# Scores of the head attention in 32-row tiles of the TensorE array, over keys that are no longer masked

## The chip, the cores and the metric

The kernel runs on all 8 cores of one Trainium2 chip. Each core takes one of 8 sequences of 512 tokens with 128 channels, and computes the whole network for it; the cores exchange nothing. The metric is the device time of the slowest core, in microseconds (us).

## The reference

Four blocks follow one another, each an attention, a layer norm over its sum with x, a feed-forward, and again a layer norm. The attentions 0, 1 and 3 ("head attentions") have 16 heads of 8 channels; attention 2 has one head of 128 and is not touched.

```python
q, k, v = split(x @ W_in + b_in)          # 0 starts with a layer norm; 1 scales by a temperature
q, k = rope(q), rope(k)                    # 0 and 3; 1 adds slope[h] * (k_pos - q_pos) to its scores
scores = einsum('bhqd,bhkd->bhqk', q, k) * scale
scores = where(causal, scores, -inf)       # 1 and 3 only; 0 looks at all 512 keys
ctx = einsum('bhqk,bhkd->bhqd', softmax(scores), v)
x = layernorm(x + ctx @ W_out + b_out)
```

## The kernel before

`attention_phase` (from line 76) runs a head attention on one core; it is called for "a0" (not causal), "a1" (causal, with the position term) and "a3" (causal). The 16 heads go in 4 groups of 4. A head takes 32 of 128 channels of a stacked layout: its 8 channels of q or k as a high part and two low parts, and columns for the shift and the position term. For a group, TensorE (PE) transposes these into PSUM, and ScalarE (ACT) copies them to `qT` and `kT` [128, 512].

The softmax is computed in two passes over the scores:

- The max pass: queries on the partitions, keys along the free dimension. `max_unit` (line 255 through `scores`) fills one of three PSUM banks (`S1`), and VectorE (DVE) takes the maximum over the keys (line 575). When a group is complete, DVE writes the negated maxima, in two parts, into `q_cat` (lines 581 and 583), PE transposes `q_cat` again, and ACT copies the result to `q_shiftT` (line 427).
- The exp pass: keys on the partitions, queries along the free dimension. `exp_unit` fills one of three other banks (`ST`) with scores that now carry the shift, ACT exponentiates them into a ring of 16 tiles `probs` (line 435), and `times_v` (line 304) multiplies them with v in float32, one head to each 32-column tile of the array. A column of ones in v gives the sum.

A matmul of the scores spans all 128 rows of the array, so the other three heads of a group must be zero in one operand: `k_maskT` holds a copy of k for each head, multiplied by `head_mask`. ACT (line 391), GpSimd (POOL, line 465) and for group 0 DVE (line 556) make these 16 tiles of 128x512. In a causal attention a bfloat16 matmul with the identity adds the mask to each diagonal 128x128 block, in both passes (lines 273 and 294).

The order on each engine is written out by hand. PE works in slots: in slot n it issues unit n of the max pass, then unit n - LAG of the exp pass, then, where one is due, the product with v, and the transposes. `a0` has 64 units in a pass, of one 512-column matmul each; `a1` and `a3` have 44, some of which put 2 or 4 short heads into a bank. LAG is 20 in `a0` and 14 in `a1` and `a3`. `keep_clock_up` (line 73) issues matmuls on zeros in stretches where PE would idle.

## Time and profile before

| what | value |
|---|---|
| time, median of 2 runs (range) | 535.3 us (535.19 to 535.41) |
| the profiled execution's own time | 528.41 us |
| its span, slowest core (core 6) | 526.9 us (others 520.8 to 524.3) |
| busy share of the span: PE, DVE, ACT, POOL | 87%, 59%, 53%, 32% |
| granted TensorE clock, core 6, mean | 0.957 |
| `a0` from its first instruction to its last, core 6 | 9.8 to 103.1 us |
| `a1` likewise | 187.8 to 267.5 us |
| `a3` likewise | 364.9 to 442.0 us |

The three phases are 250 of 527 us. Busy time of PE is that of matmuls which overlap one another, with ends that are modelled; the distance from one start to the next says more than a duration. A granted clock of 1.00 is 2.4 GHz, 0.50 is 1.2 GHz. "a_" stands before the tiles of every attention, so lines are told apart by their time.

### The profile page before, as it was taken

The page shows a single profiled execution, that of the slowest core. Times are in us where ns is not written, and L with a number is a line of the kernel's source. Part 1 is how long each engine was busy: PE and PEld are TensorE (multiplying, and loading weights), DVE is VectorE, ACT ScalarE, POOL GpSimd, SP SyncE. Part 2 cuts the span into 40 slices and gives each one's busy share as a digit, 9 for nine tenths or more (in the row PEclk, how much of TensorE's full clock was granted, in tenths as well). Part 3 has the DMA queues.
Part 4 walks back from the last instruction along what each step waited for, and adds up shares of the span by engine and source line. Part 5 has one row for each costly group of instructions (what it writes and reads, how often), then busy time and mean ns, then how long its engine had stood idle before and what let it go on. Part 6 is the DMA issues. An engine that isn't in the chain of part 4 may idle for free. (4 is left out here: it accounts for less than half of the span.)

```text
span 526.9 us, 8596 instructions; the slowest of 8 cores (520.8 to 526.9 us)
## 1 busy us (share of the span) xinstructions
PE 458.7 (87%) x2392; PEld 283.7 (54%) x2392; DVE 308.7 (59%) x628; ACT 277.3 (53%) x503; POOL 168.6 (32%) x140
## 2 busy tenths in 40 slices
PE   6979998798999789999979979887999998569993
PEld 2544443463677547665547735544665554346662
DVE  3588770367999646654152225664775504674984
ACT  1166668266776226656456412461575563845761
POOL 3155000047798203500035000351380000432760
PEclk9899999978999889999999999899999999997997
DMA  4970000000000050000000010000900000000000
GB/s 106 262 235 1 1 2 1 1 1 2 1 1 0 1 197 23 2 1 2 1 0 1 0 45 32 2 1 0 320 1 2 1 1 0 1 2 0 2 1 21
DMA packets 6261, 16.80 MB, mean 32 GB/s; under 512 B 1956, under 2 KB 4656, under 8 KB 5576
## 3 DMA queue, kind: packets, MB, share of 16 engines
q1 hardware_dynamic: 6216, 16.25, 9.8%
q8 instruction: 22, 0.36, 0.3%
q14 instruction: 23, 0.19, 0.1%
HBM read 15.98 MB, written 0.26 MB: 31 GB/s over the span
## 5 line engine op out<-in xcount | busy, mean ns | idle before, releaser
L575 DVE TENSOR_REDUCE a_neg_max<-a_banks 128x1 f32<-128x512 f32 (+3 forms) x152 | 94.9, 659 | 40.0 <-PE a_banks L273 30.0
L435 ACT ACTIVATE a_probs<-a_banks 128x512 f32<-128x512 f32 (+1 forms) x152 | 81.8, 579 | 43.1 <-PE a_banks L294 30.5
L255 PE MATMUL a_banks<-a_k_maskT,a_qT 128*128 128x512 f32 (+3 forms) x192 | 71.2, 410 | 4.3 <-ACT a_qT L397 1.8
L255 PE MATMUL a_banks<-a_q_shiftT,a_k_maskT 128*128 128x512 f32 (+3 forms) x192 | 67.5, 398 | 0.8 <-ACT a_q_shiftT L427 0.7
L255 PEld LDWEIGHTS a_banks<-a_k_maskT,a_qT 128*128 128x128 f32 x192 | 36.5, 194 | 31.1 <-issue 30.0
L480 POOL TENSOR_TENSOR a_rstd<-a_var_eps,neg_half 128x4 f32<-128x4 f32 x3 | 3.1, 1037 | 146.8 <-DVE a_var_eps L63 146.8
L1494 POOL TENSOR_TENSOR m_hid_lo<-m_gelu,m_hid_hi 128x512 fp32r<-128x512 f32 x23 | 32.9, 1448 | 39.7 <-DVE m_hid_hi L1546 22.8
L255 PEld LDWEIGHTS a_banks<-a_q_shiftT,a_k_maskT 128*128 128x128 f32 x192 | 36.7, 196 | 10.3 <-issue 9.2
L304 PE MATMUL a_banks<-a_probs,v_heads 128*32 128x512 f32 (+3 forms) x384 | 40.1, 496 | 0.8 <-ACT a_outT L418 0.7
L73 PE MATMUL a_banks<-zeros 128*128 128x512 bf16 x144 | 38.2, 412 | 2.3 <-PEq L2029 2.3
L465 POOL TENSOR_SCALAR a_k_maskT<-a_kT,head_mask_sb 128x512 fp32r<-128x512 f32 x18 | 27.9, 1565 | 12.1 <-ACT a_kT L395 12.1
L971 POOL TENSOR_TENSOR m_up<-m_gate,m_up 128x512 f32<-128x512 f32 x21 | 29.1, 1387 | 8.0 <-ACT m_gate L952 8.0
L963 POOL TENSOR_TENSOR m_w_lo<-weights,m_w_hi 128x384 fp32r<-128x384 f32 x20 | 25.1, 1266 | 11.3 <-ACT m_w_hi L903 11.3
L1467 ACT ACTIVATE m_gelu<-m_hid_bank,m_b_sb 128x512 f32<-128x512 f32 x32 | 21.7, 683 | 13.5 <-PE m_hid_bank L664 10.5
L662 PE MATMUL m_out_bank<-m_hid_hi,m_w_hi 128*128 128x512 f32 x51 | 21.2, 416 | 8.5 <-POOL m_hid_lo L1494 3.8
L273 PE MATMUL a_banks<-mask_qk_sb,ident_b_sb 128*128 128x128 bf16 x128 | 28.5, 231 | 0.0
L294 PE MATMUL a_banks<-mask_kq_sb,ident_b_sb 128*128 128x128 bf16 x128 | 28.3, 230 | 0.0
L563 DVE RECIPROCAL a_r_sum<-a_banks 128x16 f32<-128x16 f32 x12 | 3.0, 254 | 40.7 <-PE a_banks L219 40.7
L73 PEld LDWEIGHTS a_banks<-zeros 128*128 128x128 bf16 x144 | 14.6, 103 | 18.3 <-issue 7.0
L1004 DVE TENSOR_TENSOR m_hid_lo<-m_up,m_hid_hi 128x512 fp32r<-128x512 f32 x22 | 23.7, 1086 | 0.9 <-ACT m_hid_hi L926 0.9
L391 ACT ACTIVATE a_k_maskT<-a_banks,head_mask_sb 128x512 fp32r<-128x512 f32 x24 | 15.5, 702 | 15.3 <-PE a_banks L219 15.3
L926 ACT ACTIVATE m_hid_hi<-m_up 128x512 fp32r<-128x512 f32 x22 | 13.9, 630 | 14.4 <-PE m_out_bank L664 13.0
(367 smaller groups left out, 1000.6 us busy)
## 6 DMA issues: line engine op xcount, KB each, us to landing
weights<-in_m_w SPq DMA_DIRECT2D x1, 4224.0 KB, 17.2
...
```

The source lines that it names most:

```text
L73: nc.tensor.matmul(bank, const["zeros"][:, 0:P], const["zeros"][:, :], start=True, stop=True)
L255: return nc.tensor.matmul(out, lhs, rhs, start=True, stop=not causal)
L273: m = nc.tensor.matmul(bank[:, t * P:(t + 1) * P], ident_b[:, :], mask_qk[:, :], start=False, stop=True)
L294: m = nc.tensor.matmul(bank[:, 0:P], ident_b[:, :], mask_kq[:, :], start=False, stop=True)
L304: m = nc.tensor.matmul(banks[R * j:R * j + R, ACC, S - lens[kt]:S], v_heads[:, kt, g * HG + j, :], probs[:, (g * NU + u) % RING, i * lens[ ...
L435: nc.scalar.activation(probs[:, n % RING, 0:len(some) * lens[kt]], banks[:, st_bank[n], 0:len(some) * lens[kt]], ACT.Exp, scale=exp_scale) ...
L465: m = nc.gpsimd.tensor_scalar(k_maskT[g][:, j, :], kT[g][:, :], head_mask[:, j:j + 1], None, ALU.mult)
L575: V.tensor_reduce(neg_max[g % 2][:, t, some[0]:some[-1] + 1], banks[:, S1[n % 3], 0:len(some) * k_len[t]].rearrange("p (j k) -> p j k", j= ...
L963: nc.gpsimd.tensor_tensor(w_parts[1][:, k % WRING, :], raw[:, k, :], w_parts[0][:, k % WRING, :], ALU.subtract).then_inc(w_lo_pool, 1)
L971: nc.gpsimd.tensor_tensor(up[k % RING][:, :], gate[k % RING][:, :], up[k % RING][:, :], ALU.mult).then_inc(gated_done, 1)
L1004: V.tensor_tensor(hid[k % HRING][1][:, :], up[k % RING][:, :], hid[k % HRING][0][:, :], ALU.subtract).then_inc(hid_lo, 1)
L1494: nc.gpsimd.tensor_tensor(lo[:, :], gelu[i][:, :], hi[:, :], ALU.subtract).then_inc(lo_by_pool, 1)
```

## The change

- The scores: a matmul takes only the 32 rows of its head (`rows_of(j)`, `tile_position=(R * j, 0)`) from `qT` and `kT`, which are now both rounded. `k_maskT`, `head_mask` and everything that makes them are gone. The exp pass takes the heads of a group turned by two (`head_of`), so that neighbouring matmuls of the two passes lie in different rows of the array.
- The segments: the work is cut into 8 segments, (group, first query tile 0 or 2), with maxima, shift and transposes for two query tiles at a time. In the exp pass a bank holds two blocks of up to 256 queries for two key tiles instead of one of up to 512. `a0` keeps 64 fills of a bank per pass, `a1` and `a3` have 48 instead of 44. LAG is 12 everywhere.
- The causal masks: in the max pass DVE adds the mask to the diagonal blocks in PSUM (`mask_diagonal`), one fill ahead of the maxima (`take_maxima`). In the exp pass nothing is added; POOL zeroes what is above the diagonal in `probs` (`affine_select`). Group 0 of `a1` is the exception: there PE still adds the mask, in the exp pass only.
- The shift: DVE writes each maximum straight into `q_cat`; k carries -1 in that column.
- The end of an attention: the last group comes back in two halves, and the output projection and the statistics of the layer norm go in halves too. Five idle matmuls become three, twice.
- The start of the program: the load of `head_mask` is gone, and DVE waits for two loads instead of three before the first barrier. The load of the second mask is gone as well.

```diff
-        lens = [S - P * kt if causal else S for kt in range(NT)]
...
-        def units(width):
-            per_bank = {t: min(HG, S // width(t)) for t in range(NT)}
-            return [(t, list(range(j, j + per_bank[t]))) for t in range(NT) for j in range(0, HG, per_bank[t])]
...
-        LAG = NU + (3 if causal else 4)
-        SHIFT_AT = 1
...
+        SEGS = [(g, t0) for g in range(NG) for t0 in (0, 2)]
+        WIDE = 2 * P
+        def max_fills(t0):
+            if not causal:
+                return [[(t0, 0, S)], [(t0 + 1, 0, S)]]
+            return [[(0, 0, P), (1, P, 2 * P)]] if t0 == 0 else [[(2, 0, 3 * P)], [(3, 0, S)]]
+        def exp_fills(t0):
+            if not causal:
+                return [[(kt, i * WIDE, t0 * P) for i, kt in enumerate(pair)] for pair in ((0, 1), (2, 3))]
+            if t0 == 0:
+                return [[(0, 0, 0), (1, WIDE, P)]]
+            return [[(0, 0, WIDE), (1, WIDE, WIDE)], [(2, 0, WIDE), (3, WIDE, 3 * P)]]
+        MAX = [(i, f, j) for i, (_, t0) in enumerate(SEGS) for f in range(len(max_fills(t0))) for j in range(HG)]
+        EXP = [(i, f, j) for i, (_, t0) in enumerate(SEGS) for f in range(len(exp_fills(t0))) for j in range(HG)]
+        CHUNKS = [(i, f) for i, (_, t0) in enumerate(SEGS) for f in range(len(exp_fills(t0)))]
+        NF = len(MAX)
...
+        SHIFT_AT = 2
+        LAG = 12
+        TURNED = 2
         TRANSPOSE_AT = (4, 7, 9)
 
-        MASKS_HERE = (2, 3, 2, 1)
+        def head_of(j):
+            return (j + TURNED) % HG
...
-        qT = [sb(f"qT{g}", [P, S], F32R) for g in range(NG)]
-        kT = [sb(f"kT{g}", [P, S]) for g in range(NG)]
-        k_maskT = [sb(f"k_maskT{g}", [P, HG, S], F32R) for g in range(NG)]
-        q_shiftT = [sb(f"q_shiftT{i}", [P, S], F32R) for i in range(2)]
+        qT, kT, q_shiftT = ([sb(f"{n}{g}", [P, S], F32R) for g in range(NG)] for n in ("qT", "kT", "q_shiftT"))
...
+        def cleared_by_pool(i, f):
+            return on_diagonal(i, f) and not masked_by_pe(i, f)
+        CLEARED = [n for n, (i, f, _) in enumerate(EXP) if cleared_by_pool(i, f)]
+        def diagonal_blocks(bank):
+            return bank.rearrange("p (b q) -> p b q", b=2)[:, :, 0:P]
...
+            def rows_of(j):
+                return slice(R * j, R * (j + 1))
+            def max_fill(n):
+                i, f, j = MAX[n]
+                g, t0 = SEGS[i]
+                if f == 0 and j == 0 and t0 == 0:
                     pe.wait_ge(qT_ready, g + 1)
-                    pe.wait_ge(k_masked, g + 1)
-                    pe.wait_ge(some_masked, g + 1)
+                    pe.wait_ge(*((kT_ready, g) if g else (first_kT_ready, 1)))
...
                 if n >= len(S1):
                     pe.wait_ge(max_done, n - len(S1) + 1)
-                for i, j in enumerate(some):
-                    at = i * k_len[t]
-                    bank = banks[:, S1[n % 3], at:at + k_len[t]]
-                    m = scores(bank, j, False, g, qT[g], slice(t * P, (t + 1) * P), slice(0, k_len[t]))
-                    if causal:
-                        m = nc.tensor.matmul(bank[:, t * P:(t + 1) * P], ident_b[:, :], mask_qk[:, :],
-                                             start=False, stop=True)
+                for t, at, keys in max_fills(t0)[f]:
+                    m = nc.tensor.matmul(banks[:, S1[n % 3], at:at + keys], qT[g][rows_of(j), t * P:(t + 1) * P],
+                                         kT[g][rows_of(j), 0:keys], start=True, stop=True, tile_position=(R * j, 0))
                 m.then_inc(s1_psum, 1)
...
+            def exp_fill(n):
+                i, f, j = EXP[n]
+                g, t0 = SEGS[i]
+                j = head_of(j)
+                if n == EXP_START[i]:
+                    pe.wait_ge(qs_ready, i + 1)
+                if n == 0:
                     pe.wait_ge(qT_ready, NG)
-                for i, j in enumerate(some):
-                    at = i * lens[kt]
-                    bank = banks[:, st_bank[n], at:at + lens[kt]]
-                    m = scores(bank, j, True, g, q_shiftT[g % 2], slice(S - lens[kt], S), slice(kt * P, (kt + 1) * P))
-                    if causal:
-                        m = nc.tensor.matmul(bank[:, 0:P], ident_b[:, :], mask_kq[:, :], start=False, stop=True)
+                    pe.wait_ge(kT_ready, NG - 1)
+                if n >= len(ST):
+                    pe.wait_ge(exp_done, n - len(ST) + 1)
+                on_pe = masked_by_pe(i, f)
+                for kt, at, col in exp_fills(t0)[f]:
+                    width = queries(t0, col)
+                    m = nc.tensor.matmul(banks[:, ST[n % 3], at:at + width], kT[g][rows_of(j), kt * P:(kt + 1) * P],
+                                         q_shiftT[g][rows_of(j), col:col + width], start=True,
+                                         stop=not on_pe, tile_position=(R * j, 0))
+                    if on_pe:
+                        m = nc.tensor.matmul(banks[:, ST[n % 3], at:at + P], mask_qk[:, :], ident_b[:, :], start=False,
+                                             stop=True)
                 m.then_inc(st_psum, 1)
...
+            def times_v(c):
+                i, f = CHUNKS[c]
+                g, t0 = SEGS[i]
+                pe.wait_ge(exp_done, LAST_EXP[c] + 1)
+                if cleared_by_pool(i, f):
+                    pe.wait_ge(cleared, CLEARED.index(LAST_EXP[c]) + 1)
...
+                for kt, at, col in exp_fills(t0)[f]:
+                    for j in range(HG):
+                        slot = (LAST_EXP[c] - HG + 1 + (j - TURNED) % HG) % RING
+                        m = nc.tensor.matmul(banks[R * j:R * j + R, ACC, col:col + queries(t0, col)],
+                                             v_heads[:, kt, g * HG + j, :],
+                                             probs[:, slot, at:at + queries(t0, col)],
+                                             start=(kt == 0), stop=(kt == last_kt), tile_position=(0, R * j))
                 m.then_inc(pv_done, 1)
...
-                        into_turn([outT[:, t * P:(t + 1) * P] for t in range(NT)], out_psum, (heads_ready, g + 1))
-            keep_clock_up(nc, banks[:, IDLE_BANK, :], const, 5)
-            pe.wait_ge(heads_ready, NG)
-            transposes(HT_BANK, [heads[:, t, :] for t in range(NT)], hT_psum)
...
             def out_of_psum(g):
-                act.wait_ge(kT_psum, g + 1)
-                for j in range(MASKS_HERE[g]):
-                    m = nc.scalar.activation(k_maskT[g][:, j, :], banks[:, K_BANK[g], :], ACT.Copy,
-                                             scale=head_mask[:, j:j + 1])
-                m.then_inc(some_masked, 1)
                 if g:
+                    act.wait_ge(kT_psum, g + 1)
                     nc.scalar.activation(kT[g][:, :], banks[:, K_BANK[g], :], ACT.Copy).then_inc(kT_ready, 1)
...
-            for g in range(1, NG):
-                pool.wait_ge(kT_ready, g)
-                for j in range(MASKS_HERE[g], HG):
-                    m = nc.gpsimd.tensor_scalar(k_maskT[g][:, j, :], kT[g][:, :], head_mask[:, j:j + 1], None, ALU.mult)
-                m.then_inc(k_masked, 1)
 
...
+            for n in CLEARED:
+                both = diagonal_blocks(probs[:, n % RING, :])
+                pool.wait_ge(exp_done, n + 1)
+                nc.gpsimd.affine_select(both, both, pattern=[[0, 2], [1, P]], compare_op=ALU.is_ge, fill=0.0, base=0,
+                                        channel_multiplier=-1).then_inc(cleared, 1)
...
-            dve.wait_ge(k_copy_psum, 1)
-            for j in range(MASKS_HERE[0], HG):
-                m = V.tensor_scalar(k_maskT[0][:, j, :], banks[:, K_COPY_BANK, :], head_mask[:, j:j + 1], None, ALU.mult)
-            m.then_inc(k_masked, 1)
...
+            dve.wait_ge(kT_psum, 1)
+            V.tensor_copy(kT[0][:, :], banks[:, K_BANK[0], :]).then_inc(first_kT_ready, 1)
...
+            def mask_diagonal(n):
+                i, f, _ = MAX[n]
+                t0 = SEGS[i][1]
+                _, at, keys = max_fills(t0)[f][-1]
+                last = at + keys
+                if t0 == 0:
+                    blocks = diagonal_blocks(banks[:, S1[n % 3], :])
+                    mask = mask_qk[:, :].unsqueeze(1).to_broadcast([P, 2, P])
+                else:
+                    blocks, mask = banks[:, S1[n % 3], last - P:last], mask_qk[:, :]
+                V.tensor_tensor(blocks, blocks, mask, ALU.add).then_inc(masked, 1)
+            def take_maxima(n):
+                i, f, j = MAX[n]
+                g, t0 = SEGS[i]
+                if causal:
+                    dve.wait_ge(masked, n + 1)
+                for t, at, keys in max_fills(t0)[f]:
+                    m = V.tensor_reduce(q_cat[:, t, g * HG + j, SHIFT:SHIFT + 1], banks[:, S1[n % 3], at:at + keys], AX.X,
+                                        ALU.max)
+                m.then_inc(max_done, 1)
...
+            for n in range(NF):
                 dve.wait_ge(s1_psum, n + 1)
-                V.tensor_reduce(neg_max[g % 2][:, t, some[0]:some[-1] + 1],
-                                banks[:, S1[n % 3], 0:len(some) * k_len[t]].rearrange("p (j k) -> p j k", j=len(some)),
-                                AX.X, ALU.max, negate=True).then_inc(max_done, 1)
-                if u == NU - 1:
-                    dve.drain()
-                    shift = q_cat[:, :, heads_of(g), SHIFT:SHIFT + 2]
-                    V.tensor_copy(shift[:, :, :, 0].bitcast(F32R), neg_max[g % 2][:, :, :])
-                    dve.drain()
-                    V.tensor_tensor(shift[:, :, :, 1], neg_max[g % 2][:, :, :], shift[:, :, :, 0],
...
+                if not causal:
+                    take_maxima(n)
+                else:
+                    mask_diagonal(n)
+                    if n:
+                        take_maxima(n - 1)
+                    if n == NF - 1:
+                        take_maxima(n)
+                for p in range(len(PIECES)):
+                    if n == back_slot[p] + 1:
+                        heads_out(p)
...
+            for half in range(2):
+                for t in (2 * half, 2 * half + 1):
+                    dve.wait_ge(y_psum, t + 1)
+                    V.tensor_tensor(y[:, t, :], banks[:, Y_BANKS[t], 0:D], x_plus_bias[:, t, :], ALU.add)
+                dve.drain()
+                for t in (2 * half, 2 * half + 1):
+                    V.bn_stats(stats[:, t, :], y[:, t, :])
...
-                sp.dma_start(const["head_mask"][:, :], I["head_mask"]).then_inc(loaded, 16)
...
-                dve.wait_ge(loaded, 3 * 16)
+                dve.wait_ge(loaded, 2 * 16)
...
-                nc.gpsimd.memset(k_cat[:, :, :, SHIFT:SHIFT + 2], 1.0)
+                nc.gpsimd.memset(k_cat[:, :, :, SHIFT:SHIFT + 2], -1.0)
```

How this moves the instructions, on three engines. On PE, in the steady part of `a1`, before (L255 is a score matmul: with `a_qT` of the max pass, with `a_q_shiftT` of the exp pass; L273 and L294 add the masks, L304 multiplies with v):

```order
L255 MATMUL a_banks<-a_k_maskT,a_qT 128x384
L273 MATMUL a_banks<-mask_qk_sb,ident_b_sb 128x128
L255 MATMUL a_banks<-a_q_shiftT,a_k_maskT 128x512
L294 MATMUL a_banks<-mask_kq_sb,ident_b_sb 128x128
L255 MATMUL a_banks<-a_k_maskT,a_qT 128x384
L273 MATMUL a_banks<-mask_qk_sb,ident_b_sb 128x128
L255 MATMUL a_banks<-a_q_shiftT,a_k_maskT 128x512
L294 MATMUL a_banks<-mask_kq_sb,ident_b_sb 128x128
L304 MATMUL a_banks<-a_probs,v_heads 32x256 x4
```

And after, in the same part (L292 max pass, L310 exp pass, L333 product with v, L247 a transpose):

```order
L292 MATMUL a_banks<-a_kT,a_qT 128x384
L310 MATMUL a_banks<-a_q_shiftT,a_kT 128x256 x2
L292 MATMUL a_banks<-a_kT,a_qT 128x384
L310 MATMUL a_banks<-a_q_shiftT,a_kT 128x256 x2
L292 MATMUL a_banks<-a_kT,a_qT 128x384
L247 MATMUL a_banks<-ident_sb,q_cat 128x128 x2
L310 MATMUL a_banks<-a_q_shiftT,a_kT 128x256 x2
L292 MATMUL a_banks<-a_kT,a_qT 128x384
L310 MATMUL a_banks<-a_q_shiftT,a_kT 128x256 x2
L333 MATMUL a_banks<-a_probs,v_heads 32x256 x4
L333 MATMUL a_banks<-a_probs,v_heads 32x128 x4
L292 MATMUL a_banks<-a_kT,a_qT 128x512
```

The mask matmuls are gone, a matmul of the exp pass is at most 256 columns wide, and the products with v come once in four slots, with two key tiles each.

On DVE, one group of `a1` before, from its first maximum to its shift:

```order
L575 TENSOR_REDUCE a_neg_max<-a_banks 128x4
L575 TENSOR_REDUCE a_neg_max<-a_banks 128x2 x2
L575 TENSOR_REDUCE a_neg_max<-a_banks 128x1 x8
L581 CAST q_cat<-a_neg_max 128x4x4
L583 TENSOR_TENSOR q_cat<-a_neg_max,q_cat 128x4x4
```

And a part of a group after (L632 adds the mask, L640 takes a maximum):

```order
L640 TENSOR_REDUCE q_cat<-a_banks 128x1 x2
L632 TENSOR_TENSOR a_banks<-a_banks,mask_qk_sb 128x2x128
L640 TENSOR_REDUCE q_cat<-a_banks 128x1 x2
L632 TENSOR_TENSOR a_banks<-a_banks,mask_qk_sb 128x128
L640 TENSOR_REDUCE q_cat<-a_banks 128x1 x2
L632 TENSOR_TENSOR a_banks<-a_banks,mask_qk_sb 128x128
L640 TENSOR_REDUCE q_cat<-a_banks 128x1
L632 TENSOR_TENSOR a_banks<-a_banks,mask_qk_sb 128x128
L640 TENSOR_REDUCE q_cat<-a_banks 128x1
```

Eleven instructions of a group became twelve additions and sixteen maxima, and the two that wrote the shift are gone.

On POOL, in `a1` before:

```order
L459 TENSOR_TENSOR q_cat<-a_qk_rot,q_cat 128x4x12x8
L459 TENSOR_TENSOR k_cat<-a_qk_rot,k_cat 128x4x12x8
L465 TENSOR_SCALAR a_k_maskT<-a_kT,head_mask_sb 128x512 x6
L474 TENSOR_TENSOR a_x_plus_bias<-x_sb,a_b_out 128x512
```

And after:

```order
L512 TENSOR_TENSOR q_cat<-a_qk_rot,q_cat 128x4x12x8
L512 TENSOR_TENSOR k_cat<-a_qk_rot,k_cat 128x4x12x8
L522 TENSOR_TENSOR a_x_plus_bias<-x_sb,a_b_out 128x512
L531 AFFINE_SELECT a_probs<-a_probs 128x2x128 x24
```

The six masked copies of k are gone, and 24 selections (32 in `a3`) stand behind `x_plus_bias`, in the order of the exponentials.

## Rows read from the trace of the kernel before

**Rows 1.** Stretches, core 6: length, busy of PE PEld DVE ACT POOL, PEclk, DMA, GB/s
```profile
27.90:78.80 50.90, 46.52 (x233) 24.79 (x233) 42.31 (x74) 33.74 (x64) 14.73 (x13) 1.00 0.16 53
78.80:92.10 13.30, 11.53 (x67) 4.82 (x67) 0.92 (x4) 11.42 (x23) 0.00 (x0) 1.00 0.00 1
92.10:103.10 11.00, 9.08 (x55) 4.59 (x52) 4.05 (x19) 1.22 (x3) 1.04 (x1) 1.00 0.01 1
201.50:245.30 43.80, 42.45 (x327) 28.36 (x327) 28.78 (x52) 26.37 (x50) 12.53 (x9) 1.00 0.01 1
245.30:256.70 11.40, 10.56 (x92) 6.48 (x94) 1.00 (x5) 8.21 (x17) 0.00 (x0) 1.00 0.01 1
```

**Rows 2.** Waits from 205 to 245 us: who waited for whom, total us, times, longest
```profile
DVE a_neg_max L575 <- PE a_banks L273: 12.9, 20, 1.5
```

**Rows 3.** Timeline of PE in the second attention: start us, us, instruction
```profile
216.10 0.47 PE L255 MATMUL a_banks<-a_k_maskT,a_qT 128*128 128x512 f32 x1
...
216.46 0.42 PE L255 MATMUL a_banks<-a_q_shiftT,a_k_maskT 128*128 128x384 f32 x1
216.72 0.23 PE L294 MATMUL a_banks<-mask_kq_sb,ident_b_sb 128*128 128x128 bf16 x1
216.88 1.06 PE L304 MATMUL a_banks<-a_probs,v_heads 128*32 128x512 f32 x8
217.88 0.50 PE L255 MATMUL a_banks<-a_k_maskT,a_qT 128*128 128x512 f32 x1
```

**Rows 4.** Timeline of PE in the first attention
```profile
54.08 0.39 PE L255 MATMUL a_banks<-a_q_shiftT,a_k_maskT 128*128 128x512 f32 x1
54.31 0.40 PE L255 MATMUL a_banks<-a_k_maskT,a_qT 128*128 128x512 f32 x1
```

**Rows 5.** Timeline of DVE in both attentions
```profile
28.45 3.08 DVE L575 TENSOR_REDUCE a_neg_max<-a_banks 128x1 f32<-128x512 f32 x5 [1.81 <-PE a_banks L255]
...
233.11 0.25 DVE L563 RECIPROCAL a_r_sum<-a_banks 128x16 f32<-128x16 f32 x1
233.43 0.29 DVE L565 TENSOR_TENSOR a_qk_tmp<-a_banks,a_r_sum 128x128 f32<-128x128 f32 x1
233.64 0.68 DVE L575 TENSOR_REDUCE a_neg_max<-a_banks 128x2 f32<-128x512 f32 x1
```

**Rows 6.** Groups by line and shape, 201.5 to 245.3 us: busy us, mean ns, idle before
```profile
L465 POOL TENSOR_SCALAR a_k_maskT<-a_kT,head_mask_sb 128x512 fp32r<-128x512 f32 x6 | 9.3, 1566 | 4.1 <-ACT a_kT L395 4.1
L575 DVE TENSOR_REDUCE a_neg_max<-a_banks 128x1 f32<-128x384 f32 x16 | 8.7, 555 | 6.4 <-PE a_banks L273 6.0
L435 ACT ACTIVATE a_probs<-a_banks 128x384 f32<-128x384 f32 x12 | 5.7, 494 | 4.6 <-PE a_banks L294 4.4
```

**Rows 7.** The start of the program: SP, PE and DVE in the timeline
```profile
4.75 0.43 SPq L2041 DMA_DIRECT2D head_mask_sb<-in_head_mask  x1
...
1.87 5.62 PE L73 MATMUL idle_bank<-zeros 128*128 128x512 bf16 x13 [1.87 <-DVE zeros L2045]
...
9.81 0.29 DVE L487 BATCH_NORM_STATS2 a_stats<-x_sb 128x6 f32<-128x128 f32 x1 [5.50 <-PEq L2029]
```

**Rows 8.** Stretches of core 7, then two of its matmuls there
```profile
36.00:38.50 2.50, 1.99 (x5) 0.74 (x4) 2.50 (x5) 1.53 (x3) 2.50 (x2) 0.99 0.54 230
38.50:45.20 6.70, 5.59 (x16) 4.37 (x16) 5.61 (x11) 2.42 (x5) 6.55 (x6) 0.50 0.00 0
...
42.73 0.63 PE L255 MATMUL a_banks<-a_q_shiftT,a_k_maskT 128*128 128x512 f32 x1
43.16 0.63 PE L255 MATMUL a_banks<-a_k_maskT,a_qT 128*128 128x512 f32 x1
```

**Rows 9.** Stretches of core 3, then one group of PE in the first
```profile
348.00:350.60 2.60, 2.60 (x11) 1.11 (x11) 2.42 (x4) 1.11 (x2) 0.58 (x2) 1.00 0.00 0
350.60:353.50 2.90, 2.83 (x7) 1.55 (x7) 2.76 (x4) 1.22 (x3) 2.63 (x2) 0.51 0.01 3
...
L1140 PE MATMUL m_u_bank<-m_coefT_hi,m_pick 8*128 8x512 f32 x2 | 0.9, 444 | 0.0
```

More of the change, by code:

```diff
@@ L312, in _ @@
                 pe.wait_ge(x_in_ready, 1)
-            transposes(X_BANK, [x_in[:, t, :] for t in range(NT)], xT_psum)
+            transposes(X_BANK, [(t, x_in[:, t, :]) for t in range(NT)], xT_psum)
             keep_clock_up(nc, banks[:, IDLE_BANK, :], const, 3)
@@ L339, in _, with output_rows, times_w_out @@
             keep_clock_up(nc, banks[:, IDLE_BANK, :], const, 6)
-            for slot in range(LAG + back_at[-1] + 1):
-                if slot < NG * NU:
-                    max_unit(slot)
+            def output_rows(half):
+                some = (2 * half, 2 * half + 1)
+                pe.wait_ge(heads_ready, NG + half)
+                if half == 0:
+                    pe.wait_ge(max_done, NF)
+                transposes(HT_BANK, [(t, heads[:, t, :]) for t in some], hT_psum)
+            def times_w_out(half):
+                pe.wait_ge(hT_ready, half + 1)
+                if half:
+                    pe.wait_ge(exp_done, NF)
+                for t in (2 * half, 2 * half + 1):
+                    nc.tensor.matmul(banks[:, Y_BANKS[t], 0:D], headsT[:, t * P:(t + 1) * P], w_out[:, :],
+                                     start=True, stop=True).then_inc(y_psum, 1)
@@ L361, in _ @@
[L361 to L367 removed]
+                if slot in SHIFTS_AT:
+                    i = SHIFTS_AT.index(slot)
+                    g, t0 = SEGS[i]
+                    pe.wait_ge(max_done, MAX_END[i])
+                    into_turn(stacked(q_cat, g, (t0, t0 + 1)), qs_psum, (qs_ready, i + 1))
```

230 lines of the change are left out of this document (104 added, 126 removed).

## The prediction

> **What bounds the kernel now.** I read the stretches of each attention first, then the waits, then the timelines. In the loop of `a1` PE is busy 42.5 of 43.8 us while DVE has 28.8 and ACT 26.4 [rows 1]; DVE's idle time ends with PE's mask matmul [rows 2]. So the causal loops are PE's. The reader should see there what a slot is made of: a 512-column score with its mask takes 0.36 us from start to start, and a 384-column one 0.30 (0.26 and 0.04), so 0.66 us for a slot of both passes; the product with v holds the scores up from 216.72 to 217.88, 1.1 us without the mask [rows 3]. In `a0` a score matmul of 512 columns takes 0.23 us [rows 4]; four slots are 8 x 0.23 + 1.1 = 2.95 us, 47 us for 64 slots, against a loop of 50.9 [rows 1]. DVE could go faster: five maxima over 512 in 3.08 us, the last one 0.68, is 0.60 each [rows 5], 38 us for 64. Behind each loop stands a stretch in which only the exp pass is left, 13.3 us for 20 units in `a0` and 11.4 for 14 in `a1`, and then an end of 11.0 us [rows 1]. `a3` repeats `a1` (43.8, 11.5 and 10.7 us), so its terms are taken from the same rows.
>
> **The start of the program.** DVE has stood idle for 5.50 us at 9.81, PE has ended its idle matmuls at 1.87 + 5.62 = 7.49, and the last load was issued at 4.75 [rows 7]: the barrier waits for `head_mask`. Without that load PE is last, and 0.4 us for the barrier gives 7.9. **-1.9 us.** What hides behind it is the load of `a0`'s own parameters, which was issued earlier; if that is late, up to 1.9 come back.
>
> **Before each loop.** Gone are ACT's masked copies (0.71 each [rows 6], two in group 0), DVE's two and four transposes. PE's first score then waits for one copy on DVE, one on ACT and the six idle matmuls. I take 0.9 us in each of three attentions, between 0 (the idle matmuls hide it) and 1.4 (two copies). POOL loses 6 x 1.57 = 9.4 us [rows 6], off the path. **-2.7 us.**
>
> **The loop of a0.** DVE becomes the slowest: 64 x 0.60 = 38.4 us, and heads brought back at 0.53 us each (reciprocal to next maximum, 233.11 to 233.64 [rows 5]), 3 x 0.53 = 1.6. PE's slot is at most as before: one matmul of 512 and two of 256, 0.47 us, plus 1.1 in every fourth. That is 0.75 a slot, more than DVE's 0.60, unless matmuls in different rows overlap. No row shows overlap between row tiles; column tiles do overlap: eight passes of 512 columns start and end within 1.06 us [rows 3], when one after another at 0.21 or more they would need 1.7. So a slot of scores lies between 0.24 (the two passes side by side) and 0.47; I take 0.30. With three banks ahead, a 1.1 us product leaves DVE short by about 0.3 us in each of 15: 4.5. Add 2 for transposes and 1.5 for a stretch at the low clock at the beginning (below). 38.4 + 1.6 + 4.5 + 2 + 1.5 = 48.0 against 50.9: **-2.9**, between -8 (no stalls) and 0 (no overlap).
>
> The Trainium skill (TensorE: Matmul & The Clock Gate, Part 3) gives a speedup of 3.07 for four row tiles with 32 rows and 512 columns. By that my estimate for the scores of a slot would be 0.47 / 3.07 = 0.15 us; the trace before cannot confirm it.
>
> **The loops of a1 and a3.** PE loses the mask matmuls (0.06 to 0.13 us each: 0.36 - 0.23, and 0.30 less 0.18 to 0.24 for 384 columns), but DVE gains them. An addition over 128 elements takes 0.21 (233.43 to 233.64 [rows 5]), a maximum over 384 0.60 - (0.68 - 0.555) = 0.47 [rows 5, 6], and 256 elements lie between 0.21 and 0.60, in proportion 0.34. A head is (0.34 + 0.21 + 0.34) + (0.21 + 0.47) + (0.21 + 0.60) = 2.38 us, a group 9.5, the phase 38.1, with heads 40.2. Before, DVE had 28.8 [rows 1]. The maxima of a fill now come one fill later, so of three banks only one is ahead: PE has one step of 0.68 to 0.89 us to answer, and a lone 512-column score takes 0.50 [rows 3]. In a slot with a product with v (12 per phase, 1.0 us each) DVE is short by about 0.45: 5.4 us. The low clock at the beginning: 1. In `a1` PE's masks in group 0 are 16, each with a change from a 32-row tile to the full array and back. Changes of this kind show before and after the product: 0.16 instead of 0.04 before it, 0.10 more than the 0.43 of its last pass behind it [rows 3], so about 0.2 a pair, 3 us of PE, of which 1 reaches DVE. Loop of `a1` 47.6, of `a3` 46.6, against 43.8: **+3.8 and +2.8**, between -3.6 (DVE alone) and +9.
>
> **Behind the loops.** 12 units are left instead of 20 and 14. In `a0` each is 0.24 + 1.1 / 4 = 0.52 on PE: 6.2 us, I take 6.7 instead of 13.3. In `a1` and `a3` 0.24 + 0.25: 6.0, taken as 6.4 instead of 11.4. **-6.6, -5.0, -5.0.** The halved ends overlap transposes, projection and statistics: **-0.7** in each of three, between 0 and -1.5.
>
> **Sum.** -1.9 - 2.7 - 2.9 + 3.8 + 2.8 - 6.6 - 10.0 - 2.1 = -19.6 us. The profiled execution took 528.4 us (span 526.9), so its like would take 508.8. The median of the runs is 535.3, 6.9 above it; I take the same gain from it: **516 us**. Everything outside the three attentions is the same code.
>
> **Rival 1, slower: the clock.** When the engine that paces is DVE, PE pauses. On core 7 between 36.0 and 38.5 us DVE takes a 512-column maximum after another without a gap, PE has one full-height score for each and nothing else, and behind it the clock is 0.50 up to 45.2, with matmuls 0.43 apart instead of 0.23 [rows 8, 4]. Height counts too: on core 3 PE is busy 2.60 of 2.60 us, six of eleven matmuls with only 8 rows (0.44 us each), and yet the next stretch is at 0.51 [rows 9]. A 32-row score stands between 8 and 128 rows. In `a1` and `a3` the full-array work that is left is the product with v, 2.9 us of a group of 11.7, and transposes. If the 1.2 GHz level then holds, a product takes 2.0 us, an answer to DVE 0.75, and four slots with one product become about 4.7 us: the product 2.0 and the scores around it 0.45 each, in which DVE, with one bank ahead, waits. Twelve times 4.7 is 56.5 us a loop; 12.7 more than before, 1.2 less behind it and 0.9 less ahead: +11 each instead of -2.8 and -3.8. `a0` keeps most of its gain, -10, because its two banks ahead let PE catch up. Sum -10 + 22 + 1 = +13: **548 us**. It decides from the point where PE's share of tall work in the causal loops no longer holds the clock. For it: rows 8 and 9. Against it: nothing but the products and transposes shows what a 32-row tile counts, and two tiles at once fill half of the array. The Trainium skill (TensorE: Matmul & The Clock Gate, Part 1) says that throttled is the default and activity releases it; the two stretches agree.
>
> **Rival 2, no change: POOL's selections, or a clock that comes and goes.** No row shows a selection. Bounds: 0.3 us for 256 elements in place, as for a DVE addition over 256 (0.34 [rows 5]), and 1.57, as for a POOL pass over 512 [rows 6]. I take 0.8, half of the latter by size, and 8 of them hide in a group of 11.7 us. At 1.57, four take 6.3 us and end 4.1 us after the last exponential, where PE comes for them after four slots, 2.9 us; PE waits 1.2 us twice a group, 7 of 8 times in full for DVE too: 9 us a phase, -19.6 + 18: **534 us**. A clock that is low in half of the causal loops gives the same: half way between 516 and 548 is 532.
>
> **Rival 3: row tiles do not overlap**, so the change does not do that part. The slot of `a0` is 0.75 at the high clock, its loop 50 instead of 48, the causal groups still DVE's: -16, **519 us**. It is a faster case at the high clock; at the low one it makes rival 1 worse, beyond my range.
>
> **Numbers.** Forecast and rival 3: 0.57 (of which 0.07 below 504: a loop without stalls gives -31). Rival 2: 0.17. Rival 1: 0.26, of which half, with `a0` low too or without overlap, above 550. So the time is **516 us**; 504 to 550 leaves out two in ten; the forecast's own range is 504 to 524. Faster than 524.6, the 2% that a measurement of this kernel can tell from no change: 0.56; within: 0.18; slower than 546.0: 0.26.
>
> **What would show it.** In the profile after: `a0` starts at 7.9 us; its maxima back to back but for the products, about 0.7 us apart; in `a1` DVE busier than PE; score matmuls of neighbouring slots starting less than 0.2 us apart (overlap); between last maximum and last exponential 6 to 7 us; and PEclk 1.0 in all loops but their first few us. The prediction is wrong if PEclk is 0.5 in the loops of `a1` and `a3`, if PE waits for POOL at the product, or if DVE's idle time in the causal loops is far above 6 us.

## The result, and the profile after

The changed kernel takes **583.8 us** (median, 579.4 to 596.2) against 535.1 before: 1.104 times as long, 95% interval 1.093 to 1.114. The ratios here and below compare only executions in which neither die was slowed down, so they are not quite those of the medians. Forecast were 516 us, with a range of 504 to 550. The profiled execution spans 585.3 us, before 526.9. Its slowest core is core 3. From its page: busy time of PE, the row of PEclk in 40 slices, and the costliest groups (busy us, mean ns of one | idle time before, and what ended it):

```profile
PE 505.8 (86%) x2512; PEld 304.8 (52%) x2512; DVE 331.2 (57%) x743; ACT 269.2 (46%) x505; POOL 162.0 (28%) x177
PEclk9855555698999886555579999778755555889997
L640 DVE TENSOR_REDUCE q_cat<-a_banks 128x1 f32<-128x512 f32 (+2 forms) x192 | 98.9, 548 | 34.9 <-PE a_banks L292 34.9
L292 PE MATMUL a_banks<-a_kT,a_qT 32*128 32x512 f32 (+3 forms) x192 | 84.5, 627 | 26.6 <-DVE q_cat L640 26.5
L632 DVE TENSOR_TENSOR a_banks<-a_banks,mask_qk_sb 128x128 f32<-128x128 f32 (+1 forms) x96 | 32.5, 340 | 50.2 <-PE a_banks L292 50.1
L531 POOL TENSOR_SCALAR_AFFINE_SELECT a_probs<-a_probs 128x256 f32<-128x256 f32 x56 | 22.2, 407 | 123.5 <-ACT a_probs L487 123.5
```

The three runs of fives in PEclk are the three loops. The stretches of core 3 answer to [rows 1] (length, busy time and count of PE, PEld, DVE, ACT, POOL, PEclk, DMA share, GB/s):

```profile
25.40:29.60 4.20, 2.99 (x17) 1.75 (x16) 3.08 (x5) 1.95 (x5) 3.58 (x4) 1.00 0.95 298
29.60:100.50 70.90, 66.15 (x395) 37.09 (x394) 37.84 (x63) 34.75 (x67) 1.58 (x3) 0.50 0.07 24
100.50:112.30 11.80, 10.56 (x76) 5.35 (x76) 0.63 (x4) 7.46 (x16) 0.00 (x0) 0.64 0.01 1
...
224.20:286.50 62.30, 54.49 (x307) 30.87 (x307) 37.01 (x103) 23.84 (x50) 6.34 (x16) 0.50 0.00 1
...
422.20:481.80 59.60, 50.02 (x304) 29.75 (x303) 38.20 (x108) 24.75 (x51) 10.30 (x25) 0.50 0.03 11
```

Stage by stage, as in [rows 1]: a loop goes from the first score to the last maximum, "behind the loop" from there to the last exponential, and the end from there to the last write of the attention.

| stage | before | after | change | forecast |
|---|---|---|---|---|
| up to `a0`'s first score | 27.9 | 25.4 | -2.5 | -2.8 |
| loop of `a0` | 50.9 | 75.1 | **+24.2** | -2.9 |
| loop of `a1` | 43.8 | 67.3 | **+23.5** | +3.8 |
| loop of `a3` | 43.8 | 62.8 | **+19.0** | +2.8 |
| behind the loops | 13.3, 11.4, 11.5 | 11.8, 11.1, 11.0 | -2.3 | -16.6 |
| the three ends | 11.0, 10.8, 10.7 | 10.0, 10.2, 10.5 | -1.8 | -2.1 |
| ahead of `a1`'s and `a3`'s first scores | 13.7, 11.1 | 12.6, 11.2 | -1.0 | -1.8 |
| all other phases | 267.0 | 266.3 | -0.7 | 0 |

So 67 us were lost in the loops, and the clock is at its lower level (1.2 GHz) in them but for the first 3 to 5 us.

What a step costs there is in PE's timeline of `a0` (start, duration, instruction):

```profile
61.77 1.94 PE L333 MATMUL a_banks<-a_probs,v_heads 128*32 128x256 f32 x16
63.63 0.79 PE L292 MATMUL a_banks<-a_kT,a_qT 32*128 32x512 f32 x1
63.64 0.79 PE L310 MATMUL a_banks<-a_q_shiftT,a_kT 32*128 32x256 f32 x2
64.36 1.11 PE L247 MATMUL a_banks<-ident_sb,a_outT 128*128 128x128 f32 x4
```

The scores of two heads start side by side (a few ns apart), so the tiles do overlap. But the product holds PE for 1.9 us, and behind the pair stand transposes that wait until the pair is through; the next scores start at 65.40. So in 3.6 us DVE gets one score. Core 5 lets one compare, since there the clock came back in the middle of `a0`:

```profile
40.00:64.00 24.00, 21.94 (x141) 11.64 (x141) 10.68 (x18) 11.27 (x22) 0.00 (x0) 0.50 0.00 1
68.00:88.00 20.00, 17.49 (x179) 10.19 (x177) 15.21 (x26) 14.29 (x28) 0.00 (x0) 1.00 0.01 2
```

DVE's maxima come every 1.27 us around the first stretch (18 of them, 43.5 to 65.0) and every 0.86 in the second (23, 68.5 to 87.5). The kernel before needs 0.81 (52 of them on core 6, 35.1 to 76.6). The clock is the larger part, but even at 2.4 GHz this kernel's slot is no faster than before.

### The profile page after: what moved, and what is told of

The parts are those of the page before. It is cut to its first block and busy times, and to the rows that moved or that the text cites. A ratio compares the mean times of both kernels' runs of the same rounds, so it can differ in the third digit from the quotient of the medians.

```text
span 585.3 us, 9210 instructions; the slowest of 8 cores (568.0 to 585.3 us)
## 1 busy us (share of the span) xinstructions
PE 505.8 (86%) x2512; PEld 304.8 (52%) x2512; DVE 331.2 (57%) x743; ACT 269.2 (46%) x505; POOL 162.0 (28%) x177
## 5 line engine op out<-in xcount | busy, mean ns | idle before, releaser
L640 DVE TENSOR_REDUCE q_cat<-a_banks 128x1 f32<-128x512 f32 (+2 forms) x192 | 98.9, 548 | 34.9 <-PE a_banks L292 34.9
L292 PE MATMUL a_banks<-a_kT,a_qT 32*128 32x512 f32 (+3 forms) x192 | 84.5, 627 | 26.6 <-DVE q_cat L640 26.5
L310 PE MATMUL a_banks<-a_q_shiftT,a_kT 32*128 32x256 f32 (+1 forms) x320 | 78.2, 463 | 2.7 <-ACT a_probs L487 2.6
L292 PEld LDWEIGHTS a_banks<-a_kT,a_qT 32*128 32x128 f32 x192 | 39.3, 278 | 60.6 <-issue 59.5
L333 PE MATMUL a_banks<-a_probs,v_heads 128*32 128x256 f32 (+1 forms) x640 | 68.8, 578 | 0.3 <-ACT a_probs L487 0.3
L310 PEld LDWEIGHTS a_banks<-a_q_shiftT,a_kT 32*128 32x128 f32 x320 | 52.9, 303 | 17.9 <-issue 16.9
L632 DVE TENSOR_TENSOR a_banks<-a_banks,mask_qk_sb 128x128 f32<-128x128 f32 (+1 forms) x96 | 32.5, 340 | 50.2 <-PE a_banks L292 50.1
L531 POOL TENSOR_SCALAR_AFFINE_SELECT a_probs<-a_probs 128x256 f32<-128x256 f32 x56 | 22.2, 407 | 123.5 <-ACT a_probs L487 123.5
L333 PEld LDWEIGHTS a_banks<-a_probs,v_heads 128*32 128x32 f32 x640 | 23.7, 156 | 26.1 <-issue 24.5
L1037 POOL TENSOR_TENSOR m_w_lo<-weights,m_w_hi 128x384 fp32r<-128x384 f32 x20 | 25.5, 1282 | 11.8 <-ACT m_w_hi L977 11.8
L247 PE MATMUL a_banks<-ident_sb,q_cat 128*128 128x128 f32 x96 | 27.0, 404 | 0.6 <-DVE q_cat L640 0.6
L616 DVE RECIPROCAL a_r_sum<-a_banks 128x16 f32<-128x16 f32 (+1 forms) x15 | 3.5, 234 | 40.8 <-PE a_banks L247 40.8
L73 PEld LDWEIGHTS a_banks<-zeros 128*128 128x128 bf16 x132 | 13.7, 106 | 15.0 <-issue 8.1
```

Source lines behind the costliest of these rows:

```text
L73: nc.tensor.matmul(bank, const["zeros"][:, 0:P], const["zeros"][:, :], start=True, stop=True)
L247: m = nc.tensor.transpose(by_tile(bank)[:, t, :], tile, ident[:, :])
L292: m = nc.tensor.matmul(banks[:, S1[n % 3], at:at + keys], qT[g][rows_of(j), t * P:(t + 1) * P], kT[g][rows_of(j), 0:keys], start=True, sto ...
L310: m = nc.tensor.matmul(banks[:, ST[n % 3], at:at + width], kT[g][rows_of(j), kt * P:(kt + 1) * P], q_shiftT[g][rows_of(j), col:col + width ...
L333: m = nc.tensor.matmul(banks[R * j:R * j + R, ACC, col:col + queries(t0, col)], v_heads[:, kt, g * HG + j, :], probs[:, slot, at:at + quer ...
L632: V.tensor_tensor(blocks, blocks, mask, ALU.add).then_inc(masked, 1)
```

## The experiments

Theory 1: 32-row scores do not hold 2.4 GHz, and the rest follows. Theory 2: DVE and PE are coupled too tightly (masks on DVE, maxima one fill later), at any clock. Below, a loop is from DVE's first maximum to its last: before 50.3, 42.7 and 42.7 us (core 6), the changed kernel 74.5, 66.1 and 61.4 (core 3; `a1` is 66.0 and `a3` 60.9 on core 0).

**short_a0: the row tile alone.** On the kernel before, for `a0`:

```
-                k, q = k_maskT[g][:, j, k_at], q_src[:, q_at]
+                rows = slice(0, P) if causal else slice(R * j, R * (j + 1))
+                k, q = k_maskT[g][rows, j, k_at], q_src[rows, q_at]
...
-                return nc.tensor.matmul(out, lhs, rhs, start=True, stop=not causal)
+                return nc.tensor.matmul(out, lhs, rhs, start=True, stop=not causal,
+                                        tile_position=None if causal else (R * j, 0))
```

> The kernel before, and in a0 alone the scores as 32-row tiles: each head's rows of the same masked k and of q. All copies, masks, banks, maxima and the order stay; a1 and a3 are untouched. This is the row tile alone. Theory 1 (clock): PEclk 0.5 through the loop of a0, which grows from 50.9 us to 65 to 75; the whole at 550 to 560. Theory 2 (coupling): the clock stays at 1.0 and a0's loop is 45 to 51 us, the whole at 528 to 536. If row tiles did not overlap and the clock fell, a0's loop would be 80 or more.

554.8 us, 1.042 (1.026 to 1.058). `a0`'s loop is 70.6, the others 42.7. The later part of `a0`'s loop, in the kernel before (core 6) and then here (core 0), and a piece of PE's timeline:

```profile
39.00:78.80 39.80, 37.21 (x191) 19.15 (x191) 32.34 (x58) 26.09 (x49) 8.03 (x8) 1.00 0.00 1
```

```profile
39.00:97.40 58.40, 51.77 (x191) 19.30 (x191) 32.69 (x58) 26.56 (x49) 6.82 (x8) 0.50 0.00 1
60.09 0.81 PE L256 MATMUL a_banks<-a_k_maskT,a_qT 32*128 32x512 f32 x3
60.69 0.64 PE L256 MATMUL a_banks<-a_q_shiftT,a_k_maskT 32*128 32x512 f32 x3
61.83 0.76 PE L256 MATMUL a_banks<-a_k_maskT,a_qT 32*128 32x512 f32 x1 [0.51 <-DVE a_neg_max L577]
```

Same order, the same number of instructions on PE, DVE and ACT, 39.8 us at 1.00 before and 58.4 at 0.50 here. PE's pauses hardly differ: it is busy 37.2 of 39.8 us and 51.8 of 58.4. Three scores run side by side (their starts are 13 ns apart), then PE has to wait for DVE's banks. This is what theory 1 says.

**tall: the row tile undone.** The changed kernel with `k_maskT[g][:, j, ...]` and all 128 rows in both passes, the masked copies as before, `head_mask` set by memsets:

> The changed kernel with the scores at full height again (k masked by head, its copies made as in the kernel before, the head mask set by memsets and not loaded); segments, masks on DVE, selections on GpSimd, 12 slots between the passes and halved ends stay. This undoes the row tiles alone. Theory 1 (clock): PEclk 1.0 in the loops, a0 at 50 us, the causal loops at 46 to 52, behind the loops the 7 us that were forecast; together 515 to 532 us. Theory 2 (coupling): a0 recovers, but the causal loops stay above 58 us and the whole above 545.

520.1 us, 0.978 (0.965 to 0.991). Core 7, the three loops:

```profile
27.70:80.70 53.00, 49.60 (x409) 36.24 (x407) 41.06 (x68) 37.32 (x75) 14.35 (x12) 0.97 0.11 39
...
194.60:241.70 47.10, 40.47 (x324) 31.39 (x324) 39.41 (x115) 28.31 (x59) 18.33 (x25) 0.93 0.00 1
...
367.00:415.80 48.80, 40.38 (x308) 31.08 (x308) 39.45 (x115) 28.11 (x58) 21.30 (x33) 0.90 0.04 12
```

The clock is back for most of the loops, with the same masks on DVE; the stretches behind the loops take 8.7, 7.1 and 7.0 us. The row tiles cost the change 64 us. Theory 2's bounds (over 545, causal loops over 58) fail. All three loops are still longer than in the kernel before (50.3, 42.7, 42.7), so what is gained lies outside them; the interval does not say whether the gain over the kernel before is more than 2%.

**rows64: how tall?** As tall, with `pair_of(j)` (64 rows) for the rows:

> The full-height variant (run tall, 520.1 us) with every score as a tile of 64 rows: the two heads' rows of the masked k, half of them zero, so the result stays the same and two tiles can run side by side instead of four. It asks how tall a score must be. If 64 rows hold the clock, the loops are 50 to 56, 47 and 50 us and the whole 518 to 545. If 64 rows lose it as 32 do (PEclk 0.5 in the loops), the loops are at least those of the changed kernel (75, 66 and 61), with less side by side: 575 to 620.

566.9 us, 1.061 (1.051 to 1.072): between the two ranges that I had expected. On core 6:

```profile
27.70:83.20 55.50, 50.14 (x408) 30.56 (x407) 40.81 (x68) 38.60 (x76) 14.40 (x12) 0.91 0.11 40
201.70:270.70 69.00, 62.37 (x321) 37.61 (x322) 40.40 (x115) 28.37 (x57) 18.30 (x25) 0.52 0.00 1
```

64 rows mostly hold the clock in `a0` (0.80 to 0.91 over the cores) and lose most of it in the causal loops (0.52 to 0.74).

**max_tall_exp_short: half of the scores short.** As tall, with `rows_of(j)` in the exp pass:

> The full-height variant, with the scores of the exp pass alone as 32-row tiles (the same rows of the masked k), those of the max pass at full height: half of the score work short. It also loses overlap, since a full-height score runs beside nothing, and changes the shape twice a slot, 0.1 us each. Theory 1 as a matter of dose: the clock goes to 0.5 in a good part of the loops, which lie between those of tall (52, 47, 50) and those of the changed kernel (75, 67, 63); the whole at 540 to 575. If only loops with nothing but short scores lose the clock, PEclk stays at 1.0 and the whole is 520 to 535.

650.2 us, 1.213 (1.202 to 1.224): outside what I expected of either. The loops are 110, 78 and 73 us, PEclk 0.54 to 0.55 (core 0). PE's timeline in `a0`:

```profile
101.61 0.80 PE L300 MATMUL a_banks<-a_k_maskT,a_qT 128*128 128x512 f32 x1
102.33 0.79 PE L318 MATMUL a_banks<-a_q_shiftT,a_k_maskT 32*128 32x256 f32 x2
103.06 0.80 PE L300 MATMUL a_banks<-a_k_maskT,a_qT 128*128 128x512 f32 x1
```

A slot takes 1.45 us of PE without a gap. A full-height score of 512 columns is followed by the next full-height one after 0.43 us at this clock [rows 8], by a short one only after 0.72. The change into the short shape costs about 0.3 us at 1.2 GHz, where I had taken 0.1 from [rows 3] at 2.4. The Trainium skill (TensorEngine Tiling, Key Properties) says that a change of tiling mode drains TensorE; the trace agrees.

**idle512: keep the clock up.** The changed kernel, with an idle matmul ahead of each score of the max pass (and of the last 12 of the exp pass):

```
+                keep_clock_up(nc, banks[:, S1[n % 3], 0:512], const, 1)
```

> The changed kernel, with one idle matmul of full height (128 rows, 512 columns of zeros) put ahead of every score of the max pass, into the bank that the score then starts anew, and for the last 12 exponentials into theirs. It adds 76 x 0.21 = 16 us of PE work to each attention, and it cuts the overlap between the two passes. Theory 1 (the clock: scores of 32 rows do not hold 2.4 GHz, and everything else follows from that): PEclk 1.0 in the three loops, a slot of about 0.21 + 0.24 + a fourth of 1.1 = 0.72 us, loops of 48 to 52 us instead of 75, 67 and 63, the whole at 525 to 545 us. Theory 2 (the coupling: masks on DVE, maxima one fill later, PE held up at whatever clock, and the low clock only follows from PE's pauses): the causal loops stay above 60 us, the whole at 565 or more.

651.2 us, 1.195 (1.171 to 1.219). Theory 1's numbers failed, and for two reasons. In `a0` the clock mostly came back (0.91 to 1.00 in the loop, 0.79 on core 0), but the time did not: on core 1 PEclk is 1.00 from 40 to 109 us (PE busy 69.0 of 69.0), and the loop takes 74.9. In the causal loops the clock hardly came back (0.54 to 0.67), although an idle matmul of full height stands in each slot and PE hardly pauses; they take 73 to 86 us on the 8 cores. `a1` on core 1:

```profile
231.00:313.00 82.00, 81.14 (x410) 39.55 (x409) 36.30 (x99) 30.33 (x61) 8.94 (x22) 0.65 0.00 1
```

Why `a0` holds the clock with it and the causal loops do not is not shown. The slot of `a0` at 2.4 GHz:

```profile
84.74 0.39 PE L73 MATMUL a_banks<-zeros 128*128 128x512 bf16 x1
85.06 0.50 PE L293 MATMUL a_banks<-a_kT,a_qT 32*128 32x512 f32 x1
85.06 0.50 PE L313 MATMUL a_banks<-a_q_shiftT,a_kT 32*128 32x256 f32 x2
85.49 0.39 PE L73 MATMUL a_banks<-zeros 128*128 128x512 bf16 x1
```

0.32 us for the idle matmul with its change, and 0.43 for the scores: 0.75, plus the product. Two 256-column scores of one head take 0.43 in their rows, where 512 columns at full height take 0.23 [rows 4]. So a short tile is only cheaper if several run beside it. Here just the pair does, since the idle matmul parts each slot from the next.

**idle_bursts: the same idle work in one piece behind each product.**

> The changed kernel with four idle matmuls of full height and 512 columns behind each product with v, into the bank of the next score: as much idle work as in idle512, but in one piece every four slots, beside a product that has the full height anyway, and with the scores left side by side. It asks what made idle512 so slow (651 us) at a higher clock. If it was the change of shape in every slot and the lost overlap, this one is at 550 to 585 us, with PEclk mostly 1.0 in a0; four slots of a0 then take the 3.0 to 3.4 us that they take at 2.4 GHz on core 5 of the changed kernel, and 0.86 more, a loop of 60 to 68 us. If it was the idle work itself, the whole is above 620.

591.3 us, 1.106 (1.099 to 1.112). 60 us less than idle512, so the change of shape in each slot and the lost overlap were most of it; but 6 above my bound, since the causal loops stayed at 64 to 73 us (PEclk 0.67 in `a1`). `a0`'s loop is 65.4 on core 5, with PEclk 0.97 to 1.00 from 40 us on, as worked out; but it is 72.7 on the slowest core, core 6, where PEclk is 0.50 from 40 to 60 us. In neither place do idle matmuls make the changed kernel faster (583.8 us).

**no_dve_mask_a3.** The changed kernel; `a3`'s max pass is not masked (its shift is then the maximum over more keys, and the softmax the same):

> The changed kernel, and in a3 the causal mask of the max pass is left out (the shift is then the maximum over all keys of the fill; the exp pass is masked as it was), with it DVE's additions and the maxima's lag of one fill. DVE loses 64 x 0.34 us, about 22 us, of a3's loop. Theory 1 (clock): a3's PE stays at 0.5 and is the bound; its loop falls only from 63 to some 55 to 60 us, the whole by 3 to 8. Theory 2 (coupling): a3's loop falls to 42 to 48 us, the whole by 15 to 20.

568.4 us. `a3`'s loop falls from 60.9 to 48.5 on core 0, at PEclk 0.54:

```profile
414.50:463.00 48.50, 45.50 (x306) 27.43 (x308) 28.36 (x68) 25.54 (x55) 12.64 (x27) 0.54 0.06 24
```

On six of the other cores the mean clock is higher (0.60 to 0.66), and the loop takes 44.6 to 46.5. That is about theory 2's number (42 to 48) at a clock near theory 1's: both are at work, and I had taken them for exclusive.

**no_lag: the lost bank.** The changed kernel:

```
                     mask_diagonal(n)
-                    if n:
-                        take_maxima(n - 1)
-                    if n == NF - 1:
-                        take_maxima(n)
+                    take_maxima(n)
```

> The changed kernel, with each fill's maxima taken right behind its own mask on DVE instead of behind the next fill's. Two of three banks are then ahead again, and DVE pays for waiting on its own addition in each of 128 causal fills. If the lost bank is what makes the masks on DVE dear at 1.2 GHz (a3's loop is 60.9 us with them and 48.6 without, though they are only 22 us of DVE's time beside 31), the causal loops fall by 3 to 8 us each and the whole to 568 to 578. If it is DVE's own time, they stay or grow by up to 128 x 0.1 us, and the whole is 582 to 597.

568.7 us, 1.062 (1.036 to 1.087); loops of `a1` and `a3` 60.7 and 54.2. Waits of DVE on PE in `a1`'s loop, first in the changed kernel and then here (total us, times, longest):

```profile
DVE a_banks L632 <- PE a_banks L292: 27.1, 32, 2.5
```

```profile
DVE a_banks L632 <- PE a_banks L292: 13.4, 17, 2.3
```

Half of DVE's wait was the one bank that the lag took. The loop of `a1` itself falls by 5.3 us and that of `a3` by 6.7, as expected. That is less than the wait that is gone, since DVE now waits for its own addition: on core 0 a maximum over 384 keys starts 0.39 us behind the start of its mask (240.56 to 240.95), where in the changed kernel one starts 0.21 us behind the mask ahead of it (240.30 to 240.51).

**same_rows: overlap of the two passes within a slot taken away** (`TURNED = 0`):

> The changed kernel, with the exp pass of a slot on the same head as its max pass (turned by 0 heads instead of 2), so that the two passes of a slot use the same 32 rows and can't run side by side; a score still can run beside the next slot's. If overlap between the passes is worth something at 1.2 GHz, each slot of a0 grows by some 0.2 to 0.4 us and the whole to 595 to 620 us. If DVE or the products hide it, 580 to 590.

587.8 us, 1.094 (1.086 to 1.102), within 1% of the changed kernel, so this overlap is worth little in the whole. At the same clock it is not nothing: on core 0 the loop of `a1` grows from 66.0 to 69.9 us and that of `a3` from 60.9 to 63.0. `a0` says nothing here, as its loop depends on when the clock comes back (63.3 to 74.5 us over the cores, 61.7 to 74.8 in the changed kernel).

**tall_pe_masks and tall_fewer_masks.** As tall; the first masks the max pass by a matmul on PE in `a1` and `a3`, the second in `a1` only, and not at all in `a3`; no maxima are delayed.

> As the full-height variant (run tall), with the max pass masked by a matmul on PE in both causal attentions, and no addition on DVE: segments, selections on GpSimd, 12 slots between the passes and halved ends are then all that differs from the kernel before. If DVE's masks held the causal loops, both fall to 42 to 45 us and the whole to 508 to 518; if PE held them, they stay at 47 and 50, and the whole at 520 or more.

523.7 us (513.6 to 524.1), which lies above the one bound and reaches below the other. On the cores without the 0.81 level the loop of `a3` is 44.3 to 45.9, against 48.8 to 50.4 in tall: DVE's masks held it, by 3 to 6 us. The loop of `a1` is 44.3 to 47.4, against 46.4 to 47.2: at most 3 us, and 47.4 on cores with a clock of 0.89, so there the masks hardly count.

> The full-height variant of the changed kernel (run tall, 520.1 us), with the masks of the max pass taken off DVE: in a1 they are added on PE again, as one more matmul behind each diagonal score, and in a3 they are left out (the shift is then the maximum over all keys of the fill; the exp pass stays masked by GpSimd's selections, and the result is the same softmax). The maxima no longer come one fill later. Both theories agree that the coupling to DVE costs something once the clock is back; they differ in how much. If DVE's masks held the causal loops of tall (47.2 and 50.2 us), a1's falls to 43 to 45, as before, and a3's to 37 to 42, the whole to 500 to 514 us. If PE alone held them, a1's stays at 47 or grows and a3's stays above 46: 516 to 524 us.

**520.1 us, 0.969 (0.964 to 0.974) of the kernel before**: it beats both kernels, though it is 6 us above what I expected and its median is no lower than that of tall. `a3`'s loop is 40.8 to 42.8 us on the cores without the 0.81 level (I had expected 37 to 42). `a1`'s is 44.3 on core 2, but 45.9 to 47.4 on the others (43 to 45). Two of its cores in `a1`, core 2 and then core 1:

```profile
191.40:235.70 44.30, 42.05 (x387) 32.11 (x386) 29.58 (x68) 27.95 (x59) 18.81 (x25) 0.96 0.01 1
```

```profile
201.80:249.20 47.40, 46.10 (x385) 34.94 (x384) 29.68 (x68) 28.07 (x58) 18.45 (x25) 0.81 0.01 2
```

Core 2's span is 502.7 us, as expected; core 1's is 517.9. The two slowest cores, 1 and 5, are among those on which the granted clock was 0.81 for a long time (below), and they set the kernel's time.

**before_less_mask: the start and a3's masks on the old kernel.**

> The kernel before with two edits in places of their own: the head mask is set by memsets on DVE instead of loaded (the start), and a3's max pass has no mask matmul (shift by the maximum over all keys; the exp pass is masked as it was). Full-height scores, so the clock is not in question. Start: DVE's first work of a0 moves from 9.81 to 7 or 8 us; whether a0's first score moves too depends on the load of a0's parameters behind it: 0 to 2.8 us. a3: 64 mask matmuls of 0.06 to 0.13 us less, 4 to 8 us, if its loop is PE's (42.7 us): 35 to 39. The whole 525 to 532 us.

527.1 us, 0.980 (0.967 to 0.993). On core 0 DVE begins `a0` at 6.62 instead of 9.81, and `a3`'s loop is 38.8 instead of 42.7 (on six cores, where the granted clock is 0.81 there, it stays at 42.6 to 42.7).

`a3`'s loop over these runs, at either clock (cores without the 0.81 level):

| masks of the max pass | mostly 2.4 GHz, tall scores | mostly 1.2 GHz, short scores |
|---|---|---|
| none | 42.8 | 48.5 |
| on PE | 45.9 | - |
| on DVE, no lag | - | 54.2 |
| on DVE, one fill later | 48.8 | 60.9 |

Either fault alone, masks on DVE or short scores with their clock, costs 6 us, both together 18. Other cores differ from these by up to 2 us, and by 4 in the field of 48.5, where the clock partly came back.

## Why the prediction was wrong

**The step that failed is the clock.** Each loop's term charged the low clock with 1 or 1.5 us at its beginning and went by matmuls at 2.4 GHz. PEclk is 0.50 in all three but for their first 3 to 5 us, and the loops take 66.7 us more than before where 3.7 more were forecast. Short_a0 and tall show that the tile's height brings this about. The rows that said so were read ([rows 8, 9]) and made rival 1, but with a chance of 0.26; "two tiles at once fill half of the array" was the argument against, and it did not hold: short_a0 has three side by side at 0.50. In rows 9 PE is busy 2.60 of 2.60 us before the clock falls, so being busy is not what was missing there; that was a warning.

**Rival 1 was mis-sized too**, 548 us where it is 584. It gave `a0` -10 because two banks ahead would let PE catch up: +24.2. PE is busy 66.2 of 70.9 us there and has nothing to catch up with. It gave the causal loops 56.5 us: 67.3 and 62.8. Its four slots of 4.7 us are 66.0 / 12 = 5.5 in `a1`. The change of shape at 1.2 GHz (about 0.3 us) and the transposes were missing from the sum; how the 0.8 us divide among them was not measured.

**The scores' term, 0.30 us a slot**, came from overlap. Overlap exists (rival 3 falls), but that of the two passes within a slot is worth under 1% (same_rows): products, transposes and DVE's banks part the scores. At 2.4 GHz the slot of `a0` is 0.86 us, not 0.75, against 0.81 before. So this loop would have been slower than before even with the clock. That is not the row tile alone: tall, with full height, needs 53.0 us for this loop where the kernel before needs 50.3.

**DVE's masks and the lost bank** were right in kind. At 2.4 GHz the loops take 48.4 and 50.1 us from first score to last maximum (tall, core 7), forecast 47.6 and 46.6: about right for `a1`, 3.5 too little for `a3`. That they cost more together with the low clock than both do alone (the table above) I did not see.

**Behind the loops**: forecast -16.6; -2.3 here, because at 1.2 GHz a unit takes longer (11.1 us for 12 in `a1`, 7.1 in tall), and -13.4 in tall (8.7, 7.1, 7.0). So this part of the mechanism was there, sized 3 us too large, and the short scores with their clock took it back.

**Start, ahead of the loops and ends**: together -5.3, forecast -6.7. DVE starts at 7.03 instead of 7.9. **Rival 2** falls: a selection takes 0.41 us (I took 0.8), the trace shows no wait of PE for one, and the clock is low in more than half of the causal loops.

## What to carry to other kernels

Before giving matmuls fewer rows to run them side by side, look at what else keeps TensorE's clock: compare the granted clock of a stretch with only such matmuls, and price the whole stage at 1.2 GHz too. A second shape in the same loop costs a change each time, so count changes, not only matmuls. Costs that meet in the same queue of banks can add up to more than their sum (18 us here, where each alone costs 6): price the slower clock and the lost bank together.

## What the chip showed beside this

- **Short scores ran at either level of the clock.** Under the same code `a0`'s loop is 61.7 us on core 5 and 74.5 on core 3; on core 5 the clock came back at 64 us and stayed to the loop's end. What decides it is not shown.
- **A tile of fewer rows waits for its weights.** Two in the same rows start 0.22 us apart for 256 columns at 2.4 GHz (idle512, core 1); full-height ones 0.12 (tall, core 7). The Trainium skill (TensorE: Matmul & The Clock Gate, Part 3) says that a weight load overlaps a matmul in flight only when it goes to other rows. For the short tiles the trace agrees: the second one's load starts 0.11 us behind the first one's matmul. For full-height ones it does not: in tall the load of the second score starts 2 ns behind the start of the first, in the same rows, and there the measurement decides.
- **A third level, 0.81, comes in pairs of cores**: 0 and 1 in tall_fewer_masks (192 us), 2 and 3 in tall (140 us), not their die's others at that time. The Trainium skill (TensorE: Matmul & The Clock Gate, Part 1) names a 13/16 level that a current limiter sets for a whole die. The level agrees. The extent does so in before_less_mask for one die (cores 4 to 7, some 150 us each), but not in the two runs named, and the measurement decides. What sets it off here stays open.
